# Gate weights worked out by groups of tiles, and the gate's choice and slot list rearranged, in a fused graph and expert network

**Trace summary.** One profiled execution on the slowest core, in us unless ns is written; L12 is line 12 of the kernel. 1 busy time (PEld: TensorE's weight loads), 2 busy tenths in 40 slices (PEclk: granted clock), 3 DMA queues, 4 the chain that ended last, 5 costly groups with the idle time before them and its releaser, 6 DMA issues.

```text
span 2177.5 us, 27641 instructions
## 1 busy us (share of the span) xinstructions
PE 1715.0 (79%) x7584; PEld 1170.5 (54%) x7584; DVE 977.1 (45%) x2209; ACT 451.5 (21%) x994; POOL 1309.2 (60%) x1285
## 2 busy tenths in 40 slices
PE   1634798999999400999488898888945899999996
PEld 1534565777777300444233333333325788888885
DVE  8966799411111465555166666656665111111110
ACT  1544553222222100222000000000002232233321
POOL 0377787777777767777577777777730233333331
PEclk9855899999999755999755555666555899999998
DMA  7310000122221132663333333333353576677664
GB/s 183 123 38 7 3 4 15 33 61 48 65 45 44 38 131 83 211 203 137 108 105 105 105 105 106 104 106 104 105 116 111 154 199 188 192 200 193 194 195 122
DMA packets 196712, 239.01 MB, mean 110 GB/s; under 512 B 61182, under 2 KB 157123, under 8 KB 196195
## 3 DMA queue, kind: packets, MB, share of 16 engines
q1 hardware_dynamic: 127730, 146.29, 21.2%
q0 software_dynamic: 55792, 78.77, 16.2%
q10 hardware_dynamic: 13120, 13.11, 1.8%
HBM read 168.74 MB, written 68.19 MB: 109 GB/s over the span
## 4 chain that ended last, share of the span: by engine, by line
POOL 35%; PE 31%; issue 13%; DVE 11%; DMA 7%; ACT 2%; DVEq 0%; SPq 0%; POOLq 0%; ACTq 0%
POOL arena L648 14%; POOL pay L630 11%; PE psum L1196 10%; PE psum L1208 10%; POOL rec_c L609 9%; DMA arena<-tab_rel,arena 4%; PE psum L973 2%; PE psum L1157 1%; DVE arena L1563 1%; POOL arena L636 1%; PE psum L1084 1%; PE psum L1022 1%; DMA tab_val<-rows 1%; DVE got L1317 1%; PE psum L1186 1%
## 5 line engine op out<-in xcount | busy, mean ns | idle before, releaser
L1157 PE MATMUL psum<-arena,hot 128*128 128x256 f32 x832 | 449.3, 655 | 103.1 <-DMA arena<-tab_rel,arena 81.5
L609 POOL DMA_INDIRECT rec_c<-arena x392 | 421.0, 1074 | 119.5 <-issue 119.5
L648 POOL DMA_INDIRECT arena<-tab_rel,arena x416 | 393.3, 945 | 142.4 <-issue 103.6
L1157 PEld LDWEIGHTS psum<-arena,hot 128*128 128x128 f32 x832 | 196.1, 290 | 356.5 <-DMA arena<-tab_rel,arena 142.0
L630 POOL DMA_INDIRECT pay<-tab_src,src_sorted x256 | 243.3, 950 | 82.7 <-issue 77.7
L670 POOL DMA_INDIRECT acc_out<-arena,slot_ids x64 | 101.9, 1592 | 282.4 <-DVE arena L1945 184.0
L1609 DVE TENSOR_SCALAR hot<-psum,arena 128x128 f32<-128x128 f32 x416 | 170.2, 410 | 185.2 <-PE psum L1157 176.8
L1196 PE MATMUL psum<-arena 128*128 128x256 f32 x1024 | 228.0, 381 | 0.8 <-ACT arena L899 0.8
L1208 PE MATMUL psum<-arena 128*128 128x256 f32 x1024 | 226.3, 379 | 0.0
L1196 PEld LDWEIGHTS psum<-arena 128*128 128x128 f32 x1024 | 195.7, 191 | 28.0 <-ACT arena L899 1.2
L1208 PEld LDWEIGHTS psum<-arena 128*128 128x128 f32 x1024 | 192.1, 190 | 24.8
(11 more groups left out here) (391 smaller groups left out, 1813.2 us busy)
## 6 DMA issues: line engine op xcount, KB each, us to landing
arena<-in_L_ffn_W SPq DMA_DIRECT2D x64, 1024.0 KB, 5.4
tab_rel<-arena SPq DMA_DIRECT2D x104, 256.0 KB, 2.3
tab_y<-arena ACTq DMA_DIRECT2D x20, 640.0 KB, 3.4
arena<-tab_y SPq DMA_DIRECT2D x20, 640.0 KB, 9.4
arena<-tab_rel,arena POOLq DMA_INDIRECT x416, 2.8
rec_c<-arena POOLq DMA_INDIRECT x392, 2.2
arena<-in_L_ffn_W SPq DMA_DIRECT2D x8, 512.0 KB, 5.5
pay<-tab_src,src_sorted POOLq DMA_INDIRECT x256, 2.4
```

The source lines that it names most:

```text
L609: pool.indirect_dma_start(rec_c, bass.IndirectOffsetOnAxis(ap=pk[:, c, 3:4].bitcast(I32), axis=0), pk[:, c, :], None).then_inc(slot, 16)
L648: pool.indirect_dma_start(rel_rows[:, j % 16, :], None, tab_rel, bass.IndirectOffsetOnAxis(ap=index_rel[:, j:j + 1], axis=0)).then_inc(slo ...
L1157: pe.matmul(ps[q % 4][:, 0:D], hot[:, q % 4, :], rel_rows[:, w * 8 + q, :], start=True, stop=True).then_inc(s("rel_spread"), 1)
```

**Timings so far.**

| what | before |
|---|---|
| profiled execution, its span | 2179.27 us, 2177.5 us |
| TensorE busy, VectorE busy, GpSimd busy | 1715.0 us, 977.1 us, 1309.2 us |
| sums gathered: first VectorE instruction of the dense gate (L1698) | at 839.24 us |
| last instruction of the dense gate (L1758) begins | at 858.16 us |
| last scatter of c4 (L609) begins, landing time | at 1068.09 us, 2.08 us |
| first tokens: GpSimd L660 begins | at 1695.72 us |
| one-hot planes of the first portion, L1920 to L1923 | 0.69, 0.69, 0.69, 1.22 us |
| TensorE, 40 to 48 us stretches from 900 to 1068 us: clock granted | 1.00, 1.00, 1.00, 0.95 of full speed |

**Task.**

```python
x = x + attention(layernorm(x))
# layer 2: a graph attention on 32768 edges gives scores of 4 dense experts
agg = segment_sum(h[src] * alpha, dst) + b_gat
scores = layernorm(agg, ln_gamma, ln_beta).reshape(M, 4, 4).mean(1)
w = softmax(top_k(scores, 2))               # every expert runs on every node
x = x + sum_e w[e] * (gelu(xn @ W1[e] + b1[e]) @ W2[e] + b2[e])
# layer 3: relations
transformed = einsum('ni,rio->rno', layernorm(x), weight)     # 8 relations
x = x + relu(segment_sum(transformed[edge_type, src] * norm, dst))
# layer 4: 8 experts, each node goes to 2 of them
top_w, top_i = top_k(layernorm(x) @ Wg + bg, 2)
out = x + sum_e w_dense[:, e] * (gelu(xf @ W1[e] + b1[e]) @ W2[e] + b2[e])
```

**Patch.** The gate of layer 2 is worked out by groups of five tiles, each as soon as its own sums are in: groups 0 and 1 ahead of the relation tiles, the others among them. ScalarE instead of SyncE loads the sorted list, after its last relation copy; SyncE goes on storing. In layer 4 ScalarE takes the square root that VectorE asks for after 14 gate tiles instead of before the first. The choice is made for 20 tiles and then for 6. `chosen` is kept with the experts outside, so that one scan with resets replaces eight. One plane of node ids (offset so that they fit 16 bits) replaces two, and the portions of planes are of 2, 4 and 7 instead of 4, 4 and 5 quads. The diff is cut to its core; `top_k` inside the dense gate is as before, on five tiles.

```diff
-                    if t == NT - 3:
-                        all_landed("c4")
-                        sp.wait_ge(s("acc_done"), E0 * NB)
-                        sp.dma_start(sorted_c, rec_c.rearrange("(p t) r -> p t r", p=P)).then_inc(s("sorted_in_c"), 16)
...
-                with act.Fori(1, NT // 2 - 1) as i:
+                with act.Fori(1, 7) as i:
+                    both(i, False, False)
+                std(k)
+                with act.Fori(7, NT // 2 - 1) as i:
...
+            def weights_self(g):
+                lo, hi = score_group(g)[0], score_group(g)[-1] + 1
+                exp_of(scale2[:, lo:hi], f"self_exp{g}")
+
+            def weights_top(g):
+                lo, hi = score_group(g)[0], score_group(g)[-1] + 1
+                act.wait_ge(s("asked"), ASKS[f"std_agg{g}"])
+                act.activation(gy[:, lo:hi], gy[:, lo:hi], ACT.Sqrt, bias=eps[:, 0:1]).then_inc(s("answered"), 1)
+                exp_of(gates[:, lo:hi, 0:E0], f"top_exp0_{g}")
...
+            weights_self(0)
+            weights_top(0)
             rel_std(0)
             rel_turned(0)
+            weights_self(1)
+            weights_top(1)
             for t in range(NT):
+                g, a = t // BIG_TILES, t % BIG_TILES
                 if t + 1 < NT:
                     rel_turned(t + 1)
                 rel_kept(t)
-                if t % BIG_TILES == 2 and t // BIG_TILES + 1 < GROUPS:
-                    rel_std(t // BIG_TILES + 1)
-
-            std("gate")
+                if a == 2 and g + 1 < GROUPS:
+                    rel_std(g + 1)
+                if a == 3 and g + 2 < GROUPS:
+                    weights_self(g + 2)
+                if a == 4 and g + 2 < GROUPS:
+                    weights_top(g + 2)
+
+            for q in range(16):
+                act.wait_ge(s(f"got{q}"), END["c4"][q])
+            act.wait_ge(s("acc_done"), E0 * NB)
+            act.dma_start(sorted_c, rec_c.rearrange("(p t) r -> p t r", p=P)).then_inc(s("sorted_in_c"), 16)
+
             copies("gate")
...
+                if n // 4 in SLOT_PARTS and n % 4 == 0:
+                    pe.wait_ge(s("slot_hots"), SLOT_PARTS.index(n // 4) + 1)
+                mm = pe.matmul(ps[2][:, 0:UNITS], lane_hot[:, n // 4, :, n % 4], id_parts[:, n // 4, :, n % 4],
                                start=(n == 0), stop=(n == NB * 2 - 1))
...
+            def self_weights(g):
+                lo, hi = score_group(g)[0], score_group(g)[-1] + 1
+                n = hi - lo
+                for t in range(lo, min(hi, NB)):
+                    dve.wait_ge(s(f"got{t % 16}"), START["sum"][t % 16] + 16 * (t // 16 + 1))
+                seg_max, both_max, own = node_sum[:, lo:hi, EDGE:RES], gx[:, lo:hi, 0:SH], small2[:, lo:hi]
+                ch(tt(seg_max, seg_max, has[:, lo:hi].unsqueeze(2).to_broadcast([P, n, SH]), ALU.mult))
+                ch(tt(seg_max, seg_max, gy[:, lo:hi].unsqueeze(2).to_broadcast([P, n, SH]), ALU.add))
+                ch(tt(both_max, seg_max, own, ALU.max))
+                ch(tt(scale2[:, lo:hi, 0, :], seg_max, both_max, ALU.subtract))
+                ch(tt(scale2[:, lo:hi, 1, :], own, both_max, ALU.subtract))
+                dve.sem_inc(s("asked"), 1)
+                dve.wait_ge(s("answered"), ASKS[f"self_exp{g}"])
+                theirs, mine = scale2[:, lo:hi, 0, :], scale2[:, lo:hi, 1, :]
+                total, agg, den = node_sum[:, lo:hi, 0:SC], agg_b[:, lo:hi, 0:SC], agg_b[:, lo:hi, SC:EDGE]
+                ch(tt(den, node_sum[:, lo:hi, SC:EDGE], theirs, ALU.mult))
+                ch(tt(den, den, mine, ALU.add))
+                ch(tt(heads(total), heads(total), theirs.unsqueeze(3).to_broadcast([P, n, SH, E0]), ALU.mult))
+                ch(tt(heads(agg), heads(fe[:, lo:hi]), mine.unsqueeze(3).to_broadcast([P, n, SH, E0]), ALU.mult))
+                ch(tt(agg, agg, total, ALU.add))
...
+            def gate_weights(g):
+                lo, hi = score_group(g)[0], score_group(g)[-1] + 1
...
+                ag, den, one, feg = agg_b[:, lo:hi, 0:SC], agg_b[:, lo:hi, SC:EDGE], gy[:, lo:hi], fe[:, lo:hi]
+                ch(tsc(den, den, 1e-16, None, ALU.add))
+                ch(dve.reciprocal(small2[:, lo:hi], den))
+                ch(tt(heads(ag), heads(ag), small2[:, lo:hi].unsqueeze(3).to_broadcast([P, n, SH, E0]), ALU.mult))
+                ch(tt(ag, ag, all_t(bg_b), ALU.add))
+                ch(red(one, ag, AX.X, ALU.add))
+                ch(tsc(one, one, 1.0 / SC, None, ALU.mult))
+                ch(tt(ag, ag, per_t(one), ALU.subtract))
+                ch(tt(feg, ag, ag, ALU.mult))
+                ch(red(one, feg, AX.X, ALU.add))
+                ch(tsc(one, one, 1.0 / SC, None, ALU.mult))
+                dve.sem_inc(s("asked"), 1)
+                dve.wait_ge(s("answered"), ASKS[f"std_agg{g}"])
+                ch(dve.reciprocal(one, one))
+                ch(tt(ag, ag, per_t(one), ALU.mult))
+                ch(tt(ag, ag, all_t(gamma_b), ALU.mult))
+                ch(tt(ag, ag, all_t(beta_b), ALU.add))
+                gt, r = gates[:, lo:hi, 0:E0], gx[:, lo:hi, 0:E0]
+                ch(red(gt, ag.rearrange("p t (h e) -> p t e h", e=E0), AX.X, ALU.add))
+                ch(tsc(gt, gt, 1.0 / SH, None, ALU.mult))
+                pair = pairs_0[:, lo:hi].rearrange("p t (i j) -> p t i j", i=E0)
+                pair2 = pairs2_0[:, lo:hi].rearrange("p t (i j) -> p t i j", i=E0)
+                gi = gt.unsqueeze(3).to_broadcast([P, n, E0, E0])
+                gj = gt.unsqueeze(2).to_broadcast([P, n, E0, E0])
                 ch(tt(pair, gj, gi, ALU.is_equal))
-                ch(tt(pair, pair, lower[:].unsqueeze(1).to_broadcast([P, NT, E, E]), ALU.mult))
+                ch(tt(pair, pair, lower0[:].unsqueeze(1).to_broadcast([P, n, E0, E0]), ALU.mult))
                 ch(tt(pair2, gj, gi, ALU.is_gt))
                 ch(tt(pair, pair, pair2, ALU.add))
                 ch(red(r, pair, AX.X, ALU.add))
                 ch(tsc(r, r, 2.0, None, ALU.is_lt))
-                ch(red(gy[:], g, AX.X, ALU.max))
-                ch(tt(g, g, gy[:].unsqueeze(2).to_broadcast([P, NT, E]), ALU.subtract))
+                ch(red(one, gt, AX.X, ALU.max))
+                ch(tt(gt, gt, one.unsqueeze(2).to_broadcast([P, n, E0]), ALU.subtract))
                 dve.sem_inc(s("asked"), 1)
-                dve.wait_ge(s("answered"), ASKS[f"top_exp{m}"])
-                ch(tt(g, g, r, ALU.mult))
-                ch(red(gy[:], g, AX.X, ALU.add))
-                ch(dve.reciprocal(gy[:], gy[:]))
-                ch(tt(g, g, gy[:].unsqueeze(2).to_broadcast([P, NT, E]), ALU.mult))
-                dve.sem_inc(s(f"gates_ready{m}"), 1)
-
-            top2(0, E0, lower0)
+                dve.wait_ge(s("answered"), ASKS[f"top_exp0_{g}"])
+                ch(tt(gt, gt, r, ALU.mult))
+                ch(red(one, gt, AX.X, ALU.add))
+                ch(dve.reciprocal(one, one))
+                ch(tt(gt, gt, one.unsqueeze(2).to_broadcast([P, n, E0]), ALU.mult))
...
+            self_weights(0)
+            gate_weights(0)
             for a in range(3):
                 mix_step(0, a)
             rel_norm(0)
             rel_norm(1)
+            self_weights(1)
+            gate_weights(1)
             for t in range(NT):
                 if t + 2 < NT:
                     rel_norm(t + 2)
                 rel_kept(t)
-                if t // BIG_TILES + 1 < GROUPS:
-                    mix_step(t // BIG_TILES + 1, t % BIG_TILES)
+                g, a = t // BIG_TILES, t % BIG_TILES
+                if g + 1 < GROUPS:
+                    mix_step(g + 1, a)
+                if a == 3 and g + 2 < GROUPS:
+                    self_weights(g + 2)
+                if a == 4 and g + 2 < GROUPS:
+                    gate_weights(g + 2)
...
-            ch(tsc(id_high[:], node_id[:].unsqueeze(2).to_broadcast([P, NT, 2]), node_id[:, 0:1], float(NB * P), ALU.subtract, ALU.subtract))
+            ch(tsc(shift[:], node_id[:], float(N // 2), None, ALU.is_ge))
+            ch(dve.scalar_tensor_tensor(out=id_value[:], in0=node_id[:].unsqueeze(2).to_broadcast([P, NT, 2]), scalar=-float(N // 2),
+                                        in1=shift[:].unsqueeze(2).to_broadcast([P, NT, 2]), op0=ALU.add, op1=ALU.add))
+            ch(tsc(no_slot[:], node_id[:, NB:NB + 1], -float(N // 2), None, ALU.add))
+            ch(dve.memset(keep_run[:], 1.0))
+            ch(dve.memset(keep_run[:, :, 0:1], 0.0))
...
+            def choose(lo, hi):
+                def tokens(v):
+                    return v[:, lo:hi].unsqueeze(2).to_broadcast([P, hi - lo, E1])
+
+                def experts(v):
+                    return v.unsqueeze(1).to_broadcast([P, hi - lo, E1])
+
+                def pick_first(values, best, c):
+                    top = at_top[:, lo:hi, :]
+                    ch(red(best[:, lo:hi], values, AX.X, ALU.max))
+                    ch(tt(top, values, tokens(best), ALU.is_equal))
```

(105 more changed lines are left out.)

**After the run.** Faster: a run takes 0.87% less time than it did.

The changed kernel takes 2162.03 us (median of 4 runs, 2160.62 to 2162.85) against 2180.8 us for the kernel before beside it: 18.8 us less, ratio 0.9913 with a 95% interval of 0.9896 to 0.993.

The account below looks back on a forecast made before the run. The prediction took the chain of waits between engines to bound the kernel at two places: 4.5 us at the start of the relation gathers and 18.5 us at layer 4's gate, together 23 us, giving 2157.5 us, range 2151 to 2164.

Parts of the forecast that it names:

- The main cause: Layer 4's gate: 14 tiles put ahead of the square root let VectorE start the choice some 16 us earlier.
- the 18.5 us forecast for layer 4's gate: Layer 4's gate: sum of the earlier choice, the one scan and the removed plane, less what is given back: 18.5 us.
- the choice's start: VectorE in layer 4's gate: the choice starts near 1645.7 us instead of 1663.27, some 16 us earlier.
- just until the root: ScalarE in layer 4's gate: 14 tiles, from about 1615 us, take some 16.5 us, until the root at 1632.
- The two portions of the choice: Layer 4's choice on VectorE: two portions cost about 1 us more than one.
- One scan with resets: Layer 4's choice: one scan in place of eight saves about 1.4 us of 1.94.
- The plane's removal: Layer 4's planes of node ids: one plane of three goes, saving about 2 us.
- the 1 us to be given back: Layer 4's planes: two more instructions and more products behind the last portion give back 1 us of the plane's saving.
- the start of the relation gathers: Stores no longer queue behind the list's load on SyncE: first gather at about 1080.5 us instead of 1085.03, 4.5 us earlier.
- The step that failed: Before the relation gathers: GpSimd's scatters, not the gate or products, end the stage, and they end as before.
- The rival: Layer 2: the gate's small instructions make products end after the scatters; gathers 25 us later, 2187 us; slower overall given 0.03.
- the products' earlier start: Layer 2: the dense gate by groups starts the products some 30 us earlier, yet gains nothing itself.

**Why the prediction held, and where its terms were off.**

1. The main cause was named and was right: the place of one square root made most of the gain. Before, the 26 gate tiles of layer 4 began only after ScalarE had answered the square root, though they read X and not the root, and VectorE waited 18.57 us for them. Moving the root behind 14 tiles, alone, in the kernel before, took the time from 2180.94 to 2164.9 us (16.0 us); putting it back alone in the changed kernel gave 9.4 us of the change's 18.8 us away. Alone, everything else in the change apart from the root is worth 9.5 us, so the parts overlap.

2. The forecast was 23 us, 2157.5 us, and the time came out at 2162.03 us. Of the 18.5 us forecast for layer 4's gate, the trace shows 16.15 us from X's final pass to the first tokens: counted from that pass, the choice begins 15.9 us sooner (forecast: 1645.7 instead of 1663.27 us, 17.6), takes 3.2 us longer (forecast 1), and what follows it takes 3.4 us less (forecast 2.4). So the terms that were mis-sized are the choice's start and its length. The prediction put 14 tiles ahead of the root as lasting "just until the root": ScalarE finished them 2.4 us after VectorE had asked (asked at 1630.4, taken at 1632.77 us). The prediction had the tiles begin some 1.3 us after the start of X's final pass and last 16.5 us; the first tile's copy came 3.2 us after it, and the 14 lasted 17.1 us. With the root after 12 tiles VectorE waited 0.39 us for it instead of 2.72, and the part took 67.82 instead of 70.10 us.

3. The two portions of the choice were put at a cost of 1 us. The choice, from its first instruction to the end of `chosen_b`, took 9.26 us instead of 6.08. With one portion in the changed kernel, the time from the end of the bias to the end of `chosen_b` was 7.4 instead of 9.3 us. With the root put back first, the portions had a wait to hide (VectorE took up the first 20 tiles at 1653.57 and the last six at 1660.30 us); the root's move takes away what they were to hide. One portion with the root first was not run, so what they gain there is not shown. Another 0.7 us of the choice is the write of `chosen_b` with the experts outside, 1.08 us against 0.38 us when the root alone was moved and its order was the old one.

4. The small terms were about right. One scan with resets takes 0.58 us, 1.36 us less than the eight (forecast 1.4). But the order of `chosen` that allows it, experts outside, costs nearly as much, which the prediction left out: the 0.7 us of the write above, and 0.33 us where the one-hot choice is multiplied with `chosen`, read across its order (0.92 us against 0.59). The plane's removal shortens VectorE's one-hot work by 2.3 us (11.2 to 8.85 us; forecast 2). Of the 1 us to be given back, the two more instructions behind the products took 0.5 us, and the products gave that back: VectorE's wait for them fell from 2.45 to 1.94 us, because the 26 products of 64 columns of ids behind the last portion took 1.79 us, and the 18 of 128 columns before 2.29 us.

5. At the start of the relation gathers 4.5 us were forecast, because the last stores would no longer queue behind the load of the sorted list on SyncE. From the last scatter to the first gather the way was 16.8 and 16.9 us with the load on SyncE, and between 12.4 and 12.6 us in all six kernels with the load on ScalarE: that term was right. The load moved alone, into the kernel before, gave 5.0 us of time. In the changed kernel the gathers began only 1.9 us earlier, since its last scatter began 2.6 us later in that execution; in its three variants with the gate by groups they began 2.8 to 3.4 us earlier. The step that failed is that the scatters' end was taken as fixed. What moves it stays open: with the dense gate worked out at once in the changed kernel, the last scatter still began 1.1 us later than before and the time was 2161.69 us, so the groups neither gained nor lost a time that these runs can show.

6. The rival, that the group gate's many small instructions hold the products until after the scatters, did not come about: TensorE had finished the products and was idle for 43.93 us before the first gathered tile. In the kernel before it had been idle there for 27.32 us, so the products' earlier start had nothing to gain, as forecast.

**What to carry to other kernels.**

Where an engine answers one question and serves a stream of tiles, look whether the tiles need the answer; if not, put the answer in the stream where the question arrives: two tiles too late cost 2.3 us here, ahead of all tiles 9.4 us. Splitting a step into portions to hide a wait pays only while there is a wait; once another part of the same change removes it, the portions only cost (1.9 us here), so the parts of a change are to be priced together. A stage that starts sooner gains nothing until it is the one that ends last.

**What the runs showed of the hardware.**

In the midst of VectorE's run of twenty expert additions one of GpSimd's issues of a transfer takes far longer, wherever the run falls. First the kernel before: GpSimd's and VectorE's timelines, one row of each.

```profile
862.58 3.65 POOL L609 DMA_INDIRECT rec_c<-arena  x1 [0.30 <-issue]
```

```profile
858.58 8.41 DVE L1771 SCALAR_TENSOR_TENSOR X<-arena,gates,X 128x256 f32<-128x256 f32 x20 [0.16 <-DVE gates L1758]
```

And the same two after the change, where the run has moved ahead into the gathers of the sums.

```profile
831.96 3.65 POOL L637 DMA_INDIRECT arena<-tab_sum,seg_end  x1 [0.30 <-issue]
```

```profile
827.98 8.40 DVE L1794 SCALAR_TENSOR_TENSOR X<-arena,gates,X 128x256 f32<-128x256 f32 x20
```

An issue that takes 0.94 to 0.96 us otherwise takes 3.65 us in the midst of these twenty instructions of 0.42 us, each with two inputs in SBUF; the gathers of the sums took 34.4 instead of 31.3 us. In the profiles of the six other kernels the longest issue beside the run took 3.65 us twice, 4.05 us three times and 2.47 us once; with the dense gate at once again the run fell back among the scatters, and the long issue with it. The Trainium skill, "SBUF — State Buffer", section "SBUF: two separate sides", says that a VectorE instruction with two inputs in SBUF contends for a shared pair of ports with a GpSimd instruction that reads SBUF, and that whichever starts first holds the pair for its whole instruction. The trace agrees that GpSimd is held, but for some 2.7 us more than usual, longer than one 0.42 us instruction; whether these issues, which take their row numbers from SBUF, count as reading it, no run here shows. Of the 14 issues beside the dense gate's shorter instructions before the change (840.00 to 858 us), ten took 0.95 or 0.96 us and the longest 1.27 us.

The same count of elements, 128x208 to bf16, took VectorE 0.38 us written in its own order (`chosen_b`, with the root alone moved) and 1.08 us with the last two dimensions exchanged (after the change).
